# A graph attention kernel: another form of the tail look-up, and hop 1 with operands in PSUM

**Profile.** How to read it: one execution, slowest core, us unless ns; L and a number is a source line. 1 busy time by engine, 2 the same in 40 slices (tenths; PEclk the granted TensorE clock), 3 DMA queues, 4 the chain that set the end, 5 groups by cost and what they waited for, 6 DMA issues and landing times. The chain is left out here.

```text
span 2868.3 us, 22941 instructions
## 1 busy us (share of the span) xinstructions
PE 1211.8 (42%) x4597; PEld 811.4 (28%) x4597; DVE 1848.3 (64%) x3677; ACT 867.2 (30%) x1585; POOL 1800.7 (63%) x1607
## 2 busy tenths in 40 slices
PE   4688801354445253442342634453443434344400
PEld 4577701132212122221121422332222223222200
DVE  6967864386466455666347559876677667766753
ACT  2233204465465355555341211111111111111111
POOL 1000047377777757777574338777777777787776
PEclk8565555555555555555555655655565656656555
DMA  2243333254444444544343233222222222222210
GB/s 75 83 114 108 96 72 81 57 141 131 124 106 115 103 108 128 127 110 111 78 116 91 67 111 89 83 86 74 66 84 86 71 66 85 75 64 70 60 44 13
DMA packets 91815, 255.95 MB, mean 89 GB/s; under 512 B 31782, under 2 KB 39047, under 8 KB 91771
## 3 DMA queue, kind: packets, MB, share of 16 engines
q1 hardware_dynamic: 41403, 183.66, 20.8%
q0 software_dynamic: 50368, 71.78, 11.9%
HBM read 157.76 MB, written 102.23 MB: 91 GB/s over the span
## 5 line engine op out<-in xcount | busy, mean ns | idle before, releaser
L572 POOL DMA_INDIRECT area<-rows,gi x1176 | 1327.3, 1129 | 504.0 <-issue 377.5
L620 POOL DMA_INDIRECT out<-area,place x392 | 457.2, 1166 | 119.5 <-issue 119.5
L765 PE MATMUL psR<-area,row_t 128*98 128x512 f16 (+1 forms) x896 | 305.7, 508 | 462.0 <-DVE area L1191 346.1
L748 PE MATMUL psR<-area 128*128 128x392 f16 x392 | 198.4, 506 | 457.2 <-issue 337.0
L670 PE MATMUL psP<-V,vT 65*125 65x40 f32 (+1 forms) x1586 | 316.4, 387 | 81.5 <-issue 27.6
L670 PEld LDWEIGHTS psP<-V,vT 65*125 65x125 f32 (+1 forms) x1586 | 309.1, 304 | 99.7 <-issue 32.6
L765 PEld LDWEIGHTS psR<-area,row_t 128*98 128x98 f16 x896 | 143.3, 175 | 619.4 <-DVE area L1191 360.1
L908 ACT ACTIVATE area<-area 128x896 f32<-128x896 f32 x84 | 79.7, 949 | 581.2 <-DVE area L1270 428.6
L872 ACT ACTIVATE area<-iota_h,half_hi 128x392 f16<-128x392 f16 x392 | 238.4, 608 | 19.5 <-issue 18.1
L774 PE MATMUL psT<-ones,area 98*128 98x1 f32 x700 | 152.6, 352 | 173.7 <-DVE area L1191 151.0
L1269 DVE TENSOR_TENSOR area<-SM,rd 128x896 f32<-128x896 f32 x56 | 93.5, 1670 | 204.0 <-DMA out<-area,place 202.8
(11 more groups left out here) (269 smaller groups left out, 2292.3 us busy)
## 6 DMA issues: line engine op xcount, KB each, us to landing
rows<-area SPq DMA_DIRECT2D x50, 787.5 KB
area<-tail_digits SPq DMA_DIRECT2D x28, 896.0 KB
rows<-area SPq DMA_DIRECT2D x28, 735.0 KB
area<-rows SPq DMA_DIRECT2D x28, 735.0 KB
area<-rows SPq DMA_DIRECT2D x25, 787.5 KB
area<-rows,gi POOLq DMA_INDIRECT x1176
head_xs<-area SPq DMA_DIRECT2D x28, 448.0 KB
area<-head_xs SPq DMA_DIRECT2D x28, 448.0 KB
```

Of the source, the lines that this page charges most:

```text
L572: pool.indirect_dma_start(out=to[:, b, k, 0:tab.shape[1]], out_offset=None, in_=tab, in_offset=bass.IndirectOffsetOnAxis(ap=gi[:, b, n, k: ...
L620: pool.indirect_dma_start(out=out, out_offset=bass.IndirectOffsetOnAxis(ap=place[:, b, k:k + 1].bitcast(U32), axis=0), in_=rowO[:, b, k, 0 ...
L748: te.matmul(psC, sign_lo[:, (s0 + k) % KS, :], sign_hi[:, (s0 + k) % KS, :], start=static and t0 + k == 0, stop=True, skip_group_check=True)
L765: te.matmul(psR[g % 2][0:HH, 0:w], row_t[:, n, c, :], hot_lo[:, c, 4 * g * P:4 * g * P + w], start=c == 0 and n == 0, stop=c == HB - 1 and ...
```

**Timings so far.**

| what | value |
|---|---|
| time, median of 3 | 2861.99 us (2834.33 to 2865.51) |
| the profiled execution's own time | 2870.58 us |
| its span | 2868.3 us |
| granted TensorE clock, mean | 0.557 |
| PE busy | 1211.8 us (42%) |
| DVE busy | 1848.3 us (64%) |
| ACT busy | 867.2 us (30%) |
| POOL busy | 1800.7 us (63%) |
| L572 POOL DMA_INDIRECT (gathers), x1176 | 1327.3 us, 1129 ns each |
| L620 POOL DMA_INDIRECT (scatters), x392 | 457.2 us, 1166 ns each |

**Task.**

```python
def _agg(ent, rel, head, tail, etype, fc_w, fc_b):
    a_input = jnp.concatenate([ent[head], ent[tail]], axis=-1)
    e_input = jnp.sum((a_input @ fc_w.T + fc_b) * rel[etype], axis=-1)
    e = jax.nn.leaky_relu(e_input, negative_slope=0.2)
    m = jax.ops.segment_max(e, head, num_segments=n)
    exp_e = jnp.exp(e - m[head])
    denom = jax.ops.segment_sum(exp_e, head, num_segments=n)
    alpha = exp_e / denom[head]
    return jax.ops.segment_sum(ent[tail] * alpha[:, None], head, num_segments=n) + ent
...
for _ in range(N_HOPS):          # 2
    ent = _agg(ent, relation_emb, head, tail, edge_type, fc_w, fc_b)
    ent = ent / jnp.maximum(jnp.linalg.norm(ent, axis=-1, keepdims=True), EPS)
x = _layernorm(x + ent)
```

**Patch.** The table of rows goes through DRAM into a layout in which one digit of the tail's number (`hi`, 128 values) is the partition and the other (`lo`, 392 values) the column. A row number is a 16-bit code that is handled as the bits of a float16, so that one product of one one-hot with the table gives, for each column of 128 edges, the 392 candidates of each edge; VectorE picks among them with one scalar_tensor_tensor and its accumulated output. There are 14 picks a chunk, in five places of the chain (3, 3, 3, 3, 2), and a decode of six small instructions. In hop 1 one operand (or the output) of most VectorE instructions moves to a bank of PSUM (`held...`), except in the scan and the product ahead of it. In four places on TensorE a drain and a separate increment become an increment on the last matmul.

```diff
-                lows = tail_d[:, b, :, 0, :]
-                for c in range(HB):
-                    ve.tensor_scalar(hot_lo[:, c, :].rearrange("p (k q) -> p k q", q=P), lows, lo_id[:, c:c + 1], None, ALU.is_equal)
-                ve.tensor_scalar(hot_hi[0:HH, :].rearrange("p (k q) -> p k q", q=P), tail_d[0:HH, b, :, 1, :], lo_id[0:HH, 0:1], None,
-                                 ALU.is_equal).then_inc(s_hot, 1)
+                ve.tensor_scalar(hot[:, :].rearrange("p (k q) -> p k q", q=P), tail_d[:, b, :, :],
+                                 hi_id[:, 0:1], None, ALU.is_equal).then_inc(s_hot, 1)
...
-            def choose(j, gs):
-                for g in gs:
-                    of = slice(4 * g * P, min(4 * g + 4, K) * P)
-                    dve.wait_ge(s_look, j * 4 + g + 1)
-                    ve.tensor_tensor(chosen[0:HH, of], hot_hi[0:HH, of], psR[g % 2][0:HH, 0:of.stop - of.start],
-                                     ALU.mult).then_inc(s_took, 1)
-            def take_rows(j, sums):
-                dve.wait_ge(s_sum, j + 1)
-                ve.tensor_scalar(tail_row[:, cols(j)], sums, 1.0, None, ALU.mult).then_inc(s_rank, 1)
+            def choose(j, ks, banks):
+                for k in ks:
+                    at_k = bass.ds(j * K + k, 1)
+                    dve.wait_ge(s_look, j * K + k + 1)
+                    dve.sem_inc(s_turn_dve, 1)
+                    ve.scalar_tensor_tensor(picked[:, k, :], iota_h[:, 0:LW], tail_lo[:, at_k],
+                                            banks[k % len(banks)][:, 0:LW], ALU.is_equal, ALU.mult,
+                                            accum_out=tail_row[:, at_k]).then_inc(s_took, 1)
+            def decode(j):
+                dve.wait_ge(s_took, j * K + K)
+                dve.sem_inc(s_turn_dve, 1)
+                link(ve.tensor_scalar(code_h[:, :], tail_row[:, cols(j)], 1.0, None, ALU.mult))
+                ...      # five more on 14 columns
...              # TensorE, look(): 32 matmuls and 14 sums a chunk become 14 matmuls
+                for k in range(K):
...
+                    te.matmul(banks[k % n][:, 0:LW], hot[:, k * P:(k + 1) * P], row_of_hi[:, :],
+                              start=True, stop=True).then_inc(s_look, 1)
...              # hop 1, VectorE
-                        fa, la = (cap[:, n * R:(n + 1) * R, :].rearrange("p r k -> p k r") for n in range(2))
+                        fa, la = held_A, cap[:, 0:R, :].rearrange("p r k -> p k r")
...
                     link(ve.tensor_copy(XI[:, :, 0], S[:, :, K]))
+                    if look:
+                        choose(look[0], range(3), banks)
                     dve.wait_ge(s_ex, x0 + j + 1)
...
-                    link(ve.reciprocal(rd[:, :], S[:, C, 1:K + 1]))
+                    link(ve.reciprocal(rd_[:, :], S[:, C, 1:K + 1]))
+                    if look:
+                        choose(look[0], range(3, 6), banks)
                     if h == 1 and not (static and i == 0):
                         dve.wait_ge(s_wr[b], 16 * K * i)
...
-                        fe = first_end[:, cc]
+                        fe = (first_end if h == 0 else held_end)[:, cc]
...
-                link(ve.tensor_tensor(vv, agg, wide(rd[:, 0:K0], K0), ALU.mult))
-                ve.tensor_tensor(vv, vv, rowsH[:, :, 0:C], ALU.add).then_inc(s_sq, 1)
+                via, rd_, rs_, mean_ = (vv, rd, rs, mean) if h == 0 else (held[:, 0:K0, :], held_rd, held_rs, held_mean)
+                link(ve.tensor_tensor(via, agg, wide(rd_[:, 0:K0], K0), ALU.mult))
+                ve.tensor_tensor(vv, via, rowsH[:, :, 0:C], ALU.add).then_inc(s_sq, 1)
...
-                    link(ve.tensor_tensor(vv, vv, wide(rs[:, 0:K0], K0), ALU.mult))
-                    link(ve.tensor_tensor(vv, vv, rowsX, ALU.add))
+                    link(ve.tensor_tensor(via, vv, wide(rs_[:, 0:K0], K0), ALU.mult))
+                    link(ve.tensor_tensor(vv, via, rowsX, ALU.add))
...              # the table, once: TensorE turns it, SyncE stores it and loads it again
+            sp.wait_ge(s_tabc, 1)
+            sp.dma_start(row_codes.rearrange("(h n) -> h n", h=HH), code_t[:, :]).then_inc(s_tabs, 16)
+            sp.wait_ge(s_tabs, 16)
+            sp.dma_start(row_of_hi[:, :], row_codes.rearrange("(p n) -> p n", p=P)).then_inc(s_tabl, 16)
```

More of the change, by code:

```diff
@@ L72, in build_gnn @@
     assert E == N and HI <= 512 and full == P - 1 and PN * NCN * KN == N and NCN % 2 and NCN < NCH
-    LO, HB, HH = 512, 4, NPAD // 512
+    HB, HH, LW = 4, NPAD // (4 * P), NPAD // P
+    SPLIT, LEAST = 30720, 1024
+    assert LW == HI and NPAD < 2 * SPLIT
     SP_ = NPAD // SF
@@ L86, in build_gnn @@
     sorted_types = dram("sorted_types", [NPAD], F16)
-    tail_digits = dram("tail_digits", [T, 2, P], F16)
+    tail_digits = dram("tail_digits", [T, P], F16)
+    row_codes = dram("row_codes", [NPAD], F16)
     ctx = ExitStack()
@@ L141, in build_gnn @@
         half_lo, half_hi = sb("half_lo", [P, T]), sb("half_hi", [P, T])
[L142 to L145, removed]
+        digits = sb("digits", [P, T], F16)
+        tail_lo = sb("tail_lo", [P, T])
+        digitsT = sb("digitsT", [T // 4, 4, P], F16)
+        hi_id = sb("hi_id", [P, 1])
         place = sb("place", [P, 2, K], I32)
@@ L149, in build_gnn @@
         starts = sb("starts", [P, HI])
-        row_t = sb("row_t", [P, 2, HB, HH], F16)
+        code_i = sb("code_i", [P, HI], I16)
+        code_t = sb("code_t", [HH, HB * P], F16)
+        row_of_hi = sb("row_of_hi", [P, LW], F16)
+        code_h = sb("code_h", [P, K], F16)
+        code_f = sb("code_f", [P, K])
+        below = sb("below", [P, K])
         tail_row = sb("tail_row", [P, T])
@@ L201, in build_gnn @@
         taken[0] = 0
[L202 to L205, removed]
+        tail_d = carve(2, K, P // 2).bitcast(F16)
+        hot = carve(K * P // 2).bitcast(F16)
+        picked = carve(K, LW // 2).bitcast(F16)
         taken[0] = KN * (2 * WE + 3 * C)
@@ L250, in build_gnn @@
         psM = psT[:, 3, :]
-        psX = psR[0][:, 0:K]
         psC = psR[0][:, 0:HI]
         psK, psY = psR
+        flatT = psT[:, :, :].rearrange("p n x -> p (n x)")
+        held = flatT[:, 0:K * C].rearrange("p (k c) -> p k c", c=C)
+        held_A = flatT[:, 0:K * R].rearrange("p (k r) -> p k r", r=R)
+        held_typ = flatT[:, K * R:2 * K * R].rearrange("p (k r) -> p k r", r=R)
+        held_part = flatT[:, 1024 - CO - 1:1024]
+        small = flatT[:, 1024:1536]
+        held_end, small = small[:, 0:T], small[:, T:]
+        held_rd, held_rs, held_mean, held_iota, held_first, held_last = (
+            small[:, a:a + n] for a, n in ((0, K), (K, K), (2 * K, K), (3 * K, R), (3 * K + R, R), (3 * K + 2 * R, R)))
+        assert K * C <= 1024 - CO - 1 and 3 * K + 3 * R + T <= 512
         s_src = sem("heads_loaded")
@@ L267, in build_gnn @@
         s_turn_sp = sem("sync_turns")
+        s_turn_dve = sem("vector_turns")
         s_half = sem("digits_for_signs_ready")
@@ L289, in build_gnn @@
         s_took = sem("tail_groups_taken")
-        s_sum = sem("tail_rows_summed")
-        s_rank = sem("tail_rows_taken")
+        s_tab = sem("row_table_turned")
+        s_tabc = sem("row_table_copied")
+        s_tabs = sem("row_table_stored")
+        s_tabl = sem("row_table_loaded")
         s_exp = sem("exponentials_made")
@@ L558, in _ @@
             pool.wait_ge(s_clean, 1)
-            for of, to in ((iota_i[:, 0:R], iota_r), (node_i, node_f), (spot_i, spot_f), (lo_i, lo_id)):
+            for of, to in ((iota_i[:, 0:R], iota_r), (node_i, node_f), (spot_i, spot_f), (part_no, hi_id)):
                 gp.tensor_copy(to[:, :], of[:, :]).then_inc(s_set, 1)
@@ L646, in _ @@
             te = nc.tensor
-            pe.wait_ge(s_const, 18)
+            pe.wait_ge(s_const, 17)
             def weights():
@@ L660, in transposes @@
                     for k in range(t, min(t + KT, n)):
-                        te.transpose(psT[0:w, t // KT, (k - t) * P:(k - t) * P + parts], row(k),
+                        last = te.transpose(psT[0:w, t // KT, (k - t) * P:(k - t) * P + parts], row(k),
                                             ident[0:parts, 0:parts])
-                    pe.drain()
-                    pe.sem_inc(tr, 1)
+                    last.then_inc(tr, 1)
             def products(n, parts, w, pr):
@@ L669, in products @@
                 for k in range(n):
-                    te.matmul(psP[0:parts, k // half, (k % half) * w:(k % half + 1) * w],
+                    last = te.matmul(psP[0:parts, k // half, (k % half) * w:(k % half + 1) * w],
                                      vT[:, k * P:k * P + parts], V[:, 0:w], start=True, stop=True)
-                pe.drain()
-                pe.sem_inc(pr, 1)
+                last.then_inc(pr, 1)
             def node_transposes(j):
@@ L721, in _ @@
             pe.wait_ge(s_dig, 1)
[L722 to L726, removed]
+            for c in range(4):
```

(87 more changed lines are left out.)

69 lines of the change are left out of this document (32 added, 37 removed).

**Effect.** The edit cost 4.0% of the run time.

The kernel after the change takes 2963.32 us (median of 10, 2953.76 to 3006.93). The kernel before, on the same chip, takes 2859.12 us (median of 10, 2834.33 to 2883.72). The ratio is 1.0396, 95% interval 1.0353 to 1.0440: slower by 4%. All ratios here compare only executions within 1.5% of the fastest of their kernel, so they differ a little from the quotient of the medians (1.036 here). The profiled execution of after has a span of 2965.0 us at a mean granted clock of 0.532; before it was 2868.3 us.

A forecast was written before the change was run, and what follows sets the result against it. The prediction took GpSimd's issuing of indirect DMAs to bound hop 1, with VectorE rising to GpSimd's new level. Some 85 us saved over 28 chunks, less 8 us given back, led to 2785 us, range 2740 to 2832.

The forecast's parts named there:

- GpSimd bounds hop 1 at 41.4 us a chunk: Hop 1 before the change: GpSimd issues 28 indirect DMAs a chunk at 1.48 us each, idle only a fixed 0.30 us between.
- The two engines hold each other up at SBUF: Hop 1: issues beside VectorE's large two-SBUF-operand instructions take 2.0 us, not 0.98; up to 3.6 us a chunk removable, 100 us.
- A pick costs 0.56 us and VectorE comes to about 38 us a chunk: Hop 1: 14 picks cost 7.8 us, the decode 1.3; VectorE grows from 33.8 to about 38 us, GpSimd's new level.
- So I expect a period of 38 to 38.5 us: Hop 1: each of 28 chunks takes 38 to 38.5 us, 3 us less than before, saving some 85 us.
- The round trip of the table and the heavier picks give back 8 us: The table's trip through DRAM and heavier picks in hop 0's last chunks were to cost 8 us of the saving.
- The strongest way to the other side: Hop 1: 0.75 us picks and slower PSUM operands make VectorE the bound at 42.5 us, about 2895 us; no separate chance given.

**Why the prediction was wrong.**

The prediction was 2785 us, with 2740 to 2832 as the range and a chance of 0.80 for faster; measured were 2963.32 us, slower by 4%.

**The main cause.** In hop 1 GpSimd issues 28 indirect DMAs a chunk. Before, it was held up every few issues, beside VectorE's large instructions. The change takes most of these hold-ups away, and GpSimd issues long rows at its full pace, one every 1.25 to 1.3 us. Then stretches come in which most small steps of VectorE's sequencer (register arithmetic, semaphores) take 0.70 us instead of 0.02 to 0.06: 243 such steps in 16 stretches of hop 1, 343 us, none before. VectorE's chain stands still between its instructions, delivers the addresses of the next gathers late, and GpSimd waits for them: 240.7 us in hop 1, where it had waited for none. This outweighs the 113 us that GpSimd saves on its issues. The number that shows GpSimd's unbroken issuing as the cause: with four pauses a chunk put into it, and nothing else altered, the wait falls to 4.0 us, the slow steps to 48, the mean chunk from 47.8 to 40.1 us, and the kernel takes 2834.48 us, 0.9945 of the kernel before instead of 1.04. With twelve pauses a chunk there is no slow step at all (2977.56 us, lost to the pauses).

**GpSimd bounds hop 1 at 41.4 us a chunk, with no idle time but a fixed 0.30 us: right.** Most chunks of before measured 41.7 us.

**The two engines hold each other up at SBUF, and the change can remove up to 3.6 us a chunk, 100 us: right in size.** The issues of hop 1 took 808.5 us instead of 921.6, 113 us less, 4.0 a chunk; those beside the product and the scan still take about 2 us (2.10 and 1.89). The Trainium skill ("GPSIMD Engine Reference", section "Key points") states that GpSimd shares its SBUF interfaces with VectorE, and contends with instructions that have two SBUF inputs; this trace agrees in that the issues got cheaper as such inputs went.

**A pick costs 0.56 us and VectorE comes to about 38 us a chunk, just GpSimd's new level: right in undisturbed chunks.** Picks start 0.54 us apart, and such a chunk takes 37.4 us, in which VectorE waits nowhere for more than 0.7 us. The failing wasn't in these sizes.

**"So I expect a period of 38 to 38.5 us, 3 us less in 28 chunks, some 85 us": this step failed.** It took the undisturbed pace for the pace of every chunk, and so put the time between VectorE's instructions at nothing new. The mean chunk was 47.8 us, 10.4 us above an undisturbed one, for the slow steps of VectorE and GpSimd's wait behind them. Neither half of the change escapes it: with the operands in PSUM alone the ratio was 1.0528, with the new look-up alone 1.0620. That the old hold-ups protected the kernel before is argued, not shown: with the new look-up alone they were still there (1.7 to 2.4 us an issue), and stretches came all the same.

**The round trip of the table and the heavier picks give back 8 us: wrong in sign, small.** Hop 1 began 38 us earlier. With the new look-up the last six chunks of hop 0 took 305 to 315 us in the profiles of five kernels; with the old one 335, 349 and 359 us in three. Why wasn't traced further.

**The strongest way to the other side, picks of 0.75 us and a VectorE of 42.5 us a chunk, giving 2895 us: wrong in mechanism.** VectorE was busy only 134.15 us in 200. The kernel got slower in a way that wasn't on the list, and by more. A chance of 0.07 for slower was low for a change that moves two engines to the same level, since there a delay of either has little room to hide.

**What stays open.** What inside the chip makes a step take 0.70 us was not found. Nor is it settled what in GpSimd's issuing decides: the number in a row, the rate, or the moment in VectorE's chain; the pauses change all of them. A long row isn't needed: with four pauses 7 short stretches were left, though no row was longer than 7 issues, and with the new look-up alone stretches began after 0 to 5 undisturbed issues. The rate over 20 us doesn't separate the kernels either (11 to 16 issues ahead of a stretch after the change, 12 to 15 nearly everywhere before it). If the 23 chunks from the 3rd to the 25th all took 37.4 us, the span would be 2965.0 - 23 x 10.4 = 2726 us; that is an estimate from the chunks, and no kernel here reached it.

**What to carry to other kernels.**

An engine that is held up is also an engine that is paced: before removing what slows it, ask what its full pace may do to the others, and look in the trace for stretches where it already runs unhindered (here hop 0 had them before the change, with slow steps on ScalarE and SyncE). When instructions last as long as before but the idle time ahead of them is put down to "issue", look at the durations of the sequencer's own steps; if they are many times their usual length, test what another engine does at that time. A short pause put into the fast engine (0.85 us in the mean here, four a chunk) is a cheap test; in this case it also gave the fastest of the kernels, if only by half a per cent.

**What the runs showed of the hardware.**

- Slow stretches: steps of VectorE's sequencer that take 0.02 to 0.06 us take 0.70 us for 5 to 37 us at a time, while the durations of the instructions themselves (0.17, 0.62, 2.19 us) don't change. They come while GpSimd issues indirect DMAs at one every 1.25 to 1.3 us; 12 of the 16 after the change end within about 5 us of the moment when GpSimd begins to wait. SyncE shows such steps too. TensorE's register steps are recorded at their usual 32 to 50 ns, yet its matmuls in a stretch stand 2.1 to 2.8 us apart, 1.59 us and more of it idle.
- In hop 0, where every kernel has rows of 30 to 39 issues, ScalarE has 82 to 122 steps of 0.70 us, SyncE 51 to 102, and VectorE 2 to 23; in hop 1 ScalarE has none in any kernel.
- Breaking the runs with four pauses a chunk cut VectorE's slow steps from 243 to 48, and with twelve to none.
- One operand place (or the output) of most instructions moved from SBUF to PSUM made GpSimd's issues cheaper (scatters 1166 to 1057 ns and gathers 1185 to 1046 ns in hop 1, with only that change), and yet the kernel 5% slower.
- Adding work to the engine that bounds a stage made the kernel 4.3% faster (2834.48 us against 2963.32, on chips whose kernel before took 2854.59 and 2859.12 us).
